# A gated sequence layer on 8 cores: the squares' products placed behind the gate convolution, and the scan run over sums of four tokens

## The chip, the cores and the metric

The program runs on the 8 cores of one Trainium2 chip, each core on one sequence of a batch of 8, without traffic between cores. The time is the device time in microseconds (us) of the slowest core. TensorE (PE) multiplies matrices, VectorE (DVE) and ScalarE (ACT) work element by element, GpSimd (POOL) does small jobs, SyncE (SP) issues most of the DMAs. PEld is TensorE's loading of weights.

## What is computed

The layer is an adaptive-layernorm block: an attention-like part with running sums over the tokens, then a quantised feed-forward part. The change touches the first part. Cut to what matters (K = 32 heads of H = 32 channels, M = 4 angles, b = 8, l = 4096, D = 1024):

```python
z = causal_depthwise_conv4(x @ in_proj_w) + conv_b
x_val = z[..., :D].reshape(b, l, K, H)
x_gate = silu(z[..., D:2 * D])
p_w = exp(clip(score_scale * z[..., -K:], -20, 20)) * time_weight
phi = x_val[..., None] * theta
poly = w[0] + w[1] * x5 - w[2] * x5 ** 2            # x5 = x_val[..., None]
num_re = cumsum(p_w * poly * cos(phi), axis=tokens)
num_im = cumsum(p_w * poly * sin(phi), axis=tokens)
den = cumsum(p_w, axis=tokens)
re, im = num_re / max(den, 1e-4), num_im / max(den, 1e-4)
mean_sq = (sum(re ** 2) + sum(im ** 2)) / (2 * H * M)     # per head
y = re * rsqrt(mean_sq + 1e-5) * norm @ W_re + im * rsqrt(...) * norm @ W_im
x = x + ga * ((y * x_gate) @ out_proj_w)
```

The feed-forward part (layer norm, quantised weights and activations, gelu, two projections) is the same before and after.

## The kernel before, in words

After a setup of some 200 us, stage A goes through 8 tiles of T = 512 tokens (t = 0 to 7), and in each through 8 groups of 128 channels (oc = 0 to 7); G = 8t + oc numbers the 64 groups. The feed-forward stage comes behind it, from about 1440 us on.

Every engine has its own program in stage A, written out by hand: a loop over steps g = -3 to NG + 8 (`a_tensor`, `a_vector`, `a_scalar`, `a_gpsimd`, `a_sync`) in which each step does pieces of several groups, and engines wait for each other by semaphores (`v_scan`, `a_sq`, `p_w` and so on, counted up by one a group). An engine runs its instructions strictly in the order written. In step g (t and oc are those of g):

- TensorE: `ap_w(g-1)`: 16 products psYa<-SC and psYa<-So (L949, L952), the output projection of the running sums, then `p_wm`; in the same function, behind a wait for the squares `a_sq`, 8 products psQ<-sq (L959), the sums of squares per head, then `p_w`. `ap_gc(g+2)`: the gate's convolution, psZg<-zg,dg (L927). `ap_z(g+3)` (L910, psZv), `ap_zg(g+3)` (L919, psZg), `ap_rp(g+2)` (L937, psRp: p_w spread over the channels, from pw_sb read with stride 2). In oc 2 and 3 also `ap_sr` (L972), in oc 4 to 7 two `ap_o` (L982, the layer's output), in oc 4 `ap_zs` (L901).
- VectorE: `av_r(g+1)` (L648), `av_conv(g+2)` (L656, three), `av_scan(g)`: the product SC<-SC,g_bf (L678), the sum of even and odd tokens into psm (L684), the scan So<-mask,psm (L690), then the even tokens' running sums (L694). Then in oc 0 to 3 `av_xn` (L609), in oc 2 and 3 four `av_u` (L717), `av_poly(g+2)`: the pol product (L666, waits for ScalarE's pol) and g_bf (L669, waits for psRp), `av_yg(g-1)` (L702), in oc 5 and 6 `av_pw` and `av_den`, in oc 0 `av_sarg` (L710).
- ScalarE: `aa_sincos(g+1)` (L802, L805), in oc 1 `aa_s`, in oc 6 `aa_pw` (L841), in oc 5, 6, 7, 0 two `aa_po` (L860), `aa_gate(g+2)` (L794, waits for L927), `aa_phi(g+2)` (L815, four, and pol, L821), in oc 5 `aa_zs`, `aa_z(g+3)` (L781, L782 and, from psZg, L788), in oc 7, 0, 1, 2 `aa_stat` (L758, L761), in oc 7 `aa_dd`, last `aa_sq(g)` (L831 from So, L834 from SC). Where the function of the tables changes, a table load of 1.28 us stands before it.
- GpSimd: `ag_halo(g+3)`, which `av_conv` and `ap_gc` wait for, `ag_carry(g)` behind the scan, and in oc 7 to 2 the chain of small layer norm instructions `ag_ln` (L557 to L579), which `av_xn` waits for.

In SC, So, cv, gate and the tensors made from them the 512 tokens of a group lie sorted: 256 even ones, then 256 odd ones. SC holds 8 such rows (4 cosines, 4 sines) a partition. The scan runs over sums of an even and the next odd token, with a carried value in front of each of the 8 rows (SL = 258 columns a row), so its outputs are the running sums of the odd tokens; adding the scan's previous output to an even token's value gives the even one's. Each of `ap_w`'s two loops makes 256 columns. `sub_rows` undoes the sorting when the layer's output is stored. sq, psRp and phi have one buffer each, SC, So, cv and psYa two.

Of the kernel before, what the change touches and what calls it, by code (L numbers as in the profile page):

```python
# [7 lines left out]
F32 = mybir.dt.float32  # L8
# [5 lines left out]
ALU = mybir.AluOpType  # L14
# [10 lines left out]
K = 32  # L25
# [13 lines left out]
def build_nc(L=4096):  # L39
    T = 512  # L40
    SL = 258
# [40 lines left out]
    with contextlib.ExitStack() as S0:  # L82
# [252 lines left out]
        with contextlib.ExitStack() as SA:  # L335
# [17 lines left out]
            dD_sb = [pwdd[K:2 * K, :], srdd[K:2 * K, :]]  # L353
            dcarry = sb("dcarry", (K, 1), F32, SA)
# [23 lines left out]
            def dei(ap2):  # L378
                return ap2.rearrange("p (j r) -> p r j", r=2)

            def two(ap2):
                return ap2.rearrange("p (r j) -> p r j", r=2)
# [291 lines left out]
            def av_scan(e, G):  # L674
# [100 lines left out]
            def aa_z(e, G):  # L775
# [6 lines left out]
                e.activation(out=two(cv_sb[b][:]), in_=dei(psZv[:]),  # L782
# [26 lines left out]
            def aa_phi(e, G):  # L809
# [4 lines left out]
                for m in range(MM_):  # L814
                    i = e.activation(out=phi[:, m * T:(m + 1) * T], in_=cv_sb[b][:],  # L815
# [5 lines left out]
                e.activation(out=pol[:], in_=cv_sb[b][:], func=AF.Identity,  # L821
                             scale=col(w012, 2), bias=col(w012, 1)).then_inc(a_pol, 1)

            def aa_sq(e, G):
# [6 lines left out]
                e.activation(out=sqv[:, :, 256:512], in_=seg(So[b])[:, :, 1:257],  # L831
                             func=AF.Square)
                e.wait_ge(v_even, G + 1)
                e.activation(out=sqv[:, :, 0:256], in_=sc[:, :, 0:256], func=AF.Square).then_inc(a_sq, 1)  # L834

            def aa_pw(e, t):
# [4 lines left out]
                e.activation(out=pw_sb, in_=cs_sb[:], func=AF.Exp).then_inc(a_pw, 1)  # L841
# [89 lines left out]
            def ap_rp(e, G):  # L931
# [742 lines left out]
```

## Time and profile before

| | |
|---|---|
| median of 3 runs | 2559.46 us (2558.1 to 2562.17) |
| the profiled execution | 2559.64 us |
| its span on the slowest core (core 3) | 2558.1 us |
| spans of the 8 cores | 2547.6 to 2558.1 us |
| PE busy | 2041.5 us (80%) |
| DVE busy | 1947.8 us (76%) |
| ACT busy | 1422.5 us (56%) |
| POOL busy | 798.6 us (31%) |
| scans in stage A | 64, first start 238.7 us, last start 1388.0 us |

The span is the time from the first to the last instruction of a core. Busy times are averages over stages of different kinds; what counts for a change in stage A is the table of stretches, the lists of who waited for whom, and the instructions in order of time, all of core 3.

### The profile page before, as it was taken

To read this page: it belongs to the slowest core of one execution; us is meant where nothing else is said; L and a number is where in the kernel's file an instruction comes from. 1 tells how busy PE (TensorE), PEld (TensorE's weight loads), DVE (VectorE), ACT (ScalarE), POOL (GpSimd) and SP (SyncE) were. 2 spreads that over 40 slices of the span, in tenths; PEclk is the share of its full clock that TensorE was granted. 3 is DMA by queue.
4 is the path that set the end of the run, shared out by engine and by line. 5 is a ranking of instruction groups with operands and counts; after the bars stand their busy time and mean duration, and the time that the engine had idled before them with its cause. 6 is when DMAs were issued, how large, how long until landed. Compare 5 with 4: busy or idle time off the path is not lost.

```text
span 2558.1 us, 30731 instructions; the slowest of 8 cores (2547.6 to 2558.1 us)
## 1 busy us (share of the span) xinstructions
PE 2041.5 (80%) x8370; PEld 881.4 (34%) x8370; DVE 1947.8 (76%) x2028; ACT 1422.5 (56%) x1614; POOL 798.6 (31%) x1538
## 2 busy tenths in 40 slices
PE   5827777979888797988987400289999999999998
PEld 0202333434334343433433100134444444444443
DVE  0135897988989888898897268978888888888883
ACT  0026787888988888888886144433333343343331
POOL 0023525142242516233000000244444444444441
PEclk9768888989999898989999655589999999999999
DMA  9731202222121211111101576034434434534442
GB/s 242 262 96 36 58 9 51 50 51 54 47 59 33 59 50 51 54 47 42 38 25 33 161 258 235 4 79 113 110 92 111 116 91 107 120 92 103 116 91 62
DMA packets 250280, 224.45 MB, mean 88 GB/s; under 512 B 205896, under 2 KB 206025, under 8 KB 245886
## 3 DMA queue, kind: packets, MB, share of 16 engines
q1 hardware_dynamic: 247054, 211.08, 31.2%
q0 software_dynamic: 3056, 11.40, 2.1%
q8 instruction: 69, 1.13, 0.2%
q14 instruction: 101, 0.83, 0.1%
HBM read 144.12 MB, written 33.57 MB: 69 GB/s over the span
## 4 chain that ended last, share of the span: by engine, by line
PE 53%; DVE 16%; ACT 8%; DVEq 6%; DMA 6%; issue 6%; ACTq 2%; SPq 2%; POOLq 1%; POOL 0%
PE psO L1499 17%; PE psH L1484 17%; PE psZg L927 6%; DVE So L690 5%; PE psQ L959 4%; DVE SC L678 2%; ACT sq L834 2%; DMA wst<-w1T 2%; PE psX L972 2%; DVE cv L656 2%; ACT phi L815 2%; DVEq L667 2%; DMA wmh<-wmod 1%; PE psR L311 1%; PE psX L982 1%
## 5 line engine op out<-in xcount | busy, mean ns | idle before, releaser
L1484 PE MATMUL psH<-w1q,q1f 128*128 128x512 bf16 x2048 | 454.9, 383 | 64.1 <-ACTq L1460 35.1
L1499 PE MATMUL psO<-w2q,q2f 128*128 128x512 bf16 x2048 | 448.5, 380 | 7.1 <-DMA q2f<-q2h 7.1
L1458 ACT ACTIVATE h_act<-psH 128x1024 bf16<-128x1024 f32 x128 | 131.1, 1024 | 534.6 <-DVEq L1380 529.8
L1484 PEld LDWEIGHTS psH<-w1q,q1f 128*128 128x128 bf16 x2048 | 202.3, 99 | 311.4 <-issue 75.0
L690 DVE TENSOR_TENSOR_SCAN So<-mask,psm 128x2063 bf16<-128x2063 bf16 x64 | 285.4, 4459 | 14.0 <-issue 13.8
L1499 PEld LDWEIGHTS psO<-w2q,q2f 128*128 128x128 bf16 x2048 | 200.3, 98 | 250.3 <-issue 9.2
L927 PE MATMUL psZg<-zg,dg 128*128 128x512 f32 x512 | 257.9, 649 | 12.9 <-POOLq L542 9.6
L959 PE MATMUL psQ<-sq,gs_sb 128*32 128x512 bf16 x512 | 152.9, 452 | 132.5 <-ACT sq L834 132.5
L538 POOL COPY zv<-halo 128x3 f32<-128x3 f32 x64 | 23.1, 361 | 688.9 <-ACT zg L788 688.4
L1376 DVE SCALAR_TENSOR_TENSOR psH<-psH,cB,b1B 128x1024 f32<-128x1024 f32 x128 | 164.9, 1288 | 24.8 <-issue 15.9
L1384 DVE TENSOR_REDUCE cB<-h_act 128x1 f32<-128x1024 bf16 x128 | 156.1, 1220 | 24.1 <-issue 24.1
L815 ACT ACTIVATE phi<-cv,th_sb 128x512 int32<-128x512 f32 x256 | 162.9, 710 | 0.0
L678 DVE TENSOR_TENSOR SC<-SC,g_bf 128x4096 bf16<-128x4096 bf16 x64 | 146.7, 2292 | 15.8 <-issue 15.3
L927 PEld LDWEIGHTS psZg<-zg,dg 128*128 128x128 f32 x512 | 101.4, 210 | 154.0 <-issue 154.0
L656 DVE SCALAR_TENSOR_TENSOR cv<-zv,wcv_sb,cv 128x512 f32<-128x512 f32 x192 | 144.4, 752 | 11.3 <-POOLq L542 1.4
L802 ACT ACTIVATE SC<-phi 128x2048 bf16<-128x2048 int16 x64 | 122.3, 1911 | 39.9 <-PE psYa L952 35.9
L1461 ACT ACTIVATE junk<-h_act 128x1024 bf16<-128x1024 bf16 x128 | 135.3, 1057 | 13.7 <-issue 1.1
L919 PE MATMUL psZg<-hbf,win 128*128 128x512 bf16 x512 | 123.6, 385 | 21.9 <-ACT gate L794 21.9
L831 ACT ACTIVATE sq<-So 128x2048 bf16<-128x2048 bf16 x64 | 122.4, 1913 | 17.2 <-DVEq L693 12.1
L982 PE MATMUL psX<-wout,gate 128*128 128x512 bf16 x512 | 124.0, 399 | 3.6 <-ACT po L860 2.7
L805 ACT ACTIVATE SC<-phi 128x2048 bf16<-128x2048 int16 x64 | 121.4, 1896 | 9.6 <-DVE phi L648 9.6
L1181 PE MATMUL psO<-qc,onesf 128*128 128x16 f32 x4 | 1.2, 370 | 154.2 <-DVE qc L1120 154.2
(194 smaller groups left out, 3476.6 us busy)
## 6 DMA issues: line engine op xcount, KB each, us to landing
wmh<-wmod SPq DMA_DIRECT2D x16, 1536.0 KB, 30.6
x_sb<-x SPq DMA_DIRECT2D x48, 512.0 KB, 4.3
dg<-gdiag SPq DMA_DIRECT2D x64, 256.0 KB, 3.9
xmid<-po SPq DMA_DIRECT2D x64, 256.0 KB, 3.0
wst<-w1T SPq DMA_DIRECT2D x16, 1024.0 KB, 5.5
wst<-w2T SPq DMA_DIRECT2D x16, 1024.0 KB, 6.1
pj<-xmid SPq DMA_DIRECT2D x32, 512.0 KB, 4.6
xs<-x SPq DMA_DIRECT2D x16, 512.0 KB, 3.5
```

Of the source, the lines that this page charges most:

```text
L656: e.scalar_tensor_tensor(out=two(cv_sb[b][:]), in0=dei(zv_sb[b][:, d:d + T]), scalar=wcv_sb[:, oc * 4 + d:oc * 4 + d + 1], in1=two(cv_sb[b ...
L678: e.tensor_tensor(out=sc, in0=sc, in1=g_bf[b][:].unsqueeze(1).broadcast_to([128, 8, T]), op=ALU.mult)
L690: e.tensor_tensor_scan(out=So[b][:, 0:8 * SL - 1], data0=mask[:, 1:8 * SL], data1=psm[:, 1:8 * SL], initial=0.0, op0=ALU.mult, op1=ALU.add)
L815: i = e.activation(out=phi[:, m * T:(m + 1) * T], in_=cv_sb[b][:], func=AF.Copy, scale=col(th_sb, oc * 4 + m))
L927: i = e.matmul(psZg[:], dg_sb[G % 2][:, d * 128:(d + 1) * 128], zg_sb[G % 2][:, d:d + T], start=(d == 0), stop=(d == 3))
L959: i = e.matmul(psQ[K:2 * K, :], gs_sb[:, oc * K:(oc + 1) * K], sq[:, k * T:(k + 1) * T], start=(oc == 0 and k == 0), stop=(oc == 7 and k = ...
L982: i = e.matmul(psX[q % 2][:], gate[(8 * t + j) % NGATE][:, s * 128:(s + 1) * 128], wout_bf[j][:, hf * 512:(hf + 1) * 512], start=(j == 0), ...
L1376: e.scalar_tensor_tensor(out=slot(u, p), in0=slot(u, p), scalar=col(cB[u % 4], 13), in1=b1B[:, p * D:(p + 1) * D], op0=ALU.mult, op1=ALU.add)
L1384: e.reduce_max(out=col(cB[u % 4], 28 + p), in_=h_act[:, p * D:(p + 1) * D], axis=AX, apply_absolute_value=True)
L1461: e.activation(out=junk[:], in_=h_act[:, p * D:(p + 1) * D], func=AF.Square, accum_out=col(cB[u % 4], 20 + p))
L1484: i = e.matmul(ph, q1f[:, fc * 128:(fc + 1) * 128], w1q[:, fc * FF + n0:fc * FF + n0 + 512], start=(fc == 0), stop=(fc == 7))
L1499: i = e.matmul(ph, q2f[:, fc * 128:(fc + 1) * 128], w2q[:, fc * D + nn * 512:fc * D + (nn + 1) * 512], start=(fc == 0), stop=(fc == 31))
```

## The change

On TensorE, psQ's products leave `ap_w` for a function of their own, `ap_q`, and `a_tensor` calls it behind `ap_gc(g+2)` and `ap_rp(g+2)`; `ap_rp` itself moves from behind `ap_zg` to behind `ap_gc`. `av_yg` waits for psYa's products alone.

The tokens are sorted in two stages: cv stays sorted by even and odd, and phi, pol and all that is made from them are sorted by the remainder of the token's number by 4 (R = 4, J = 128 tokens of each, SL = J + 2 = 130). `av_scan` adds pairs (block 0 to 1, block 2 to 3), then the two pairs to one sum of four, scans 8*130-1 = 1039 columns where it scanned 2063, adds the scan's previous output to blocks 0 and 1, and then block 1 to block 2. `ap_w` makes 384 columns from SC and 128 from So, and `aa_sq` squares in the same proportion. psRp's operand is a tensor of its own, pwq, made by a second Exp in `aa_pw`.

```diff
-    SL = 258
+    R = 4
+    J = T // R
+    SL = J + 2
...
+            pwq = sb("pwq", (K, T), F32, SA)
...
+            def eo_in(ap2):
+                return ap2.rearrange("p (j r) -> p r j", r=2)
+
+            def eo(ap2):
+                return ap2.rearrange("p (r j) -> p r j", r=2)
+
             def dei(ap2):
-                return ap2.rearrange("p (j r) -> p r j", r=2)
+                return ap2.rearrange("p (j r) -> p r j", r=R)
 
             def two(ap2):
-                return ap2.rearrange("p (r j) -> p r j", r=2)
+                return ap2.rearrange("p (r j) -> p r j", r=R)
+
+            def eo_q(ap2):
+                return ap2.rearrange("p (h j a) -> p a h j", h=2, a=2)
+
+            def quad(ap2):
+                return ap2.rearrange("p (a h j) -> p a h j", a=2, h=2)
...
-                r0 = t * T + (s % 2) * 256 + s // 2
-                return slice(r0, r0 + 255, 2)
+                r0 = t * T + s
+                return slice(r0, r0 + R * (J - 1) + 1, R)
...
-                e.tensor_tensor(out=pol[:], in0=cv_sb[b][:], in1=pol[:], op=ALU.mult)
+                e.tensor_tensor(out=quad(pol[:]), in0=eo_q(cv_sb[b][:]), in1=quad(pol[:]),
+                                op=ALU.mult)
...
+                pr = SC[b][:].rearrange("p (s a r j) -> p s a r j", s=8, a=2, r=2)
+                e.tensor_tensor(out=pr[:, :, :, 1, :], in0=pr[:, :, :, 0, :],
+                                in1=pr[:, :, :, 1, :], op=ALU.add)
+                e.drain()
                 if G:
                     e.wait_ge(g_car, G)
-                e.tensor_tensor(out=seg(psm)[:, :, 2:258], in0=sc[:, :, 0:256],
-                                in1=sc[:, :, 256:512], op=ALU.add)
+                e.tensor_tensor(out=seg(psm)[:, :, 2:2 + J], in0=sc[:, :, J:2 * J],
+                                in1=sc[:, :, 3 * J:4 * J], op=ALU.add)
...
-                e.tensor_tensor(out=sc[:, :, 0:256], in0=sc[:, :, 0:256],
-                                in1=seg(So[b])[:, :, 0:256], op=ALU.add) \
+                e.tensor_tensor(out=pr[:, :, 0, :, :], in0=pr[:, :, 0, :, :],
+                                in1=seg(So[b])[:, :, 0:J].unsqueeze(2)
+                                .broadcast_to([128, 8, 2, J]), op=ALU.add)
+                e.drain()
+                e.tensor_tensor(out=sc[:, :, 2 * J:3 * J], in0=sc[:, :, J:2 * J],
+                                in1=sc[:, :, 2 * J:3 * J], op=ALU.add) \
                     .then_inc(v_even, 1)
...
-                e.wait_ge(p_w, G + 1)
+                e.wait_ge(p_wm, G + 1)
...
-                    i = e.activation(out=phi[:, m * T:(m + 1) * T], in_=cv_sb[b][:],
+                    i = e.activation(out=quad(phi[:, m * T:(m + 1) * T]),
+                                     in_=eo_q(cv_sb[b][:]),
...
-                e.activation(out=sqv[:, :, 256:512], in_=seg(So[b])[:, :, 1:257],
+                e.activation(out=sqv[:, :, 3 * J:], in_=seg(So[b])[:, :, 1:1 + J],
                              func=AF.Square)
                 e.wait_ge(v_even, G + 1)
-                e.activation(out=sqv[:, :, 0:256], in_=sc[:, :, 0:256], func=AF.Square).then_inc(a_sq, 1)
+                e.activation(out=sqv[:, :, 0:3 * J], in_=sc[:, :, 0:3 * J],
+                             func=AF.Square).then_inc(a_sq, 1)
...
-                e.activation(out=pw_sb, in_=cs_sb[:], func=AF.Exp).then_inc(a_pw, 1)
+                e.activation(out=pw_sb, in_=cs_sb[:], func=AF.Exp)
+                e.activation(out=two(pwq[:]), in_=dei(cs_sb[:]),
+                             func=AF.Exp).then_inc(a_pw, 1)
...
-                         pw_sb.rearrange("p (j r) -> p r j", r=2),
+                         pwq[:],
...
-                    e.matmul(psYa[b][:, 0:256], bd_sb[:, k * 128:(k + 1) * 128],
-                             sc[:, k, 0:256], start=(k == 0), stop=(k == 7))
+                    e.matmul(psYa[b][:, 0:3 * J], bd_sb[:, k * 128:(k + 1) * 128],
+                             sc[:, k, 0:3 * J], start=(k == 0), stop=(k == 7))
                 for k in range(8):
-                    i = e.matmul(psYa[b][:, 256:512], bd_sb[:, k * 128:(k + 1) * 128],
-                                 so[:, k, 1:257], start=(k == 0), stop=(k == 7))
+                    i = e.matmul(psYa[b][:, 3 * J:], bd_sb[:, k * 128:(k + 1) * 128],
+                                 so[:, k, 1:1 + J], start=(k == 0), stop=(k == 7))
                 i.then_inc(p_wm, 1)
+
+            def ap_q(e, G):
+                oc = G % 8
                 e.wait_ge(a_sq, G + 1)
...
                         ap_gc(e, g + 2)
+                        ap_rp(e, g + 2)
+                    if 0 <= g - 1 < NG:
+                        ap_q(e, g - 1)
...
-                        if half_ == 0 and 0 <= g + 2 < NG:
-                            ap_rp(e, g + 2)
```

## Rows read from the trace of the kernel before

**Rows 1.** Stretches: start:end and length, then busy us (count) by engine, clock, DMA.
```profile
829.20:979.20 150.00, 127.83 (x490) 55.41 (x489) 130.84 (x110) 125.72 (x139) 54.62 (x86) 0.92 0.18 50
```
**Rows 2.** Waits of DVE, 382.8 to 1279.6 us: total us, times, longest us.
```profile
DVE pol L666 <- ACT pol L821: 18.0, 6, 3.8
DVE g_bf L669 <- PE psRp L937: 14.1, 11, 1.6
...
DVE xnbf L609 <- POOLq L579: 9.2, 9, 1.7
```
**Rows 3.** Waits of ACT, 382.8 to 1279.6 us.
```profile
ACT gate L794 <- PE psZg L927: 70.2, 35, 4.7
```
**Rows 4.** Waits of PE, 382.8 to 1279.6 us.
```profile
PE psQ L959 <- ACT sq L834: 100.6, 32, 6.4
```
**Rows 5.** PE in order of time, oc 1: start, us, instruction, idle before.
```profile
843.38 3.57 PE L959 MATMUL psQ<-sq,gs_sb 128*32 128x512 bf16 x8 [5.89 <-ACT sq L834]
```
**Rows 6.** PE in order of time, oc 6 and the start of oc 7.
```profile
935.52 1.89 PE L959 MATMUL psQ<-sq,gs_sb 128*32 128x512 bf16 x8 [0.86 <-ACT sq L834]
937.34 3.70 PE L927 MATMUL psZg<-zg,dg 128*128 128x512 f32 x8
...
945.71 2.40 PE L919 MATMUL psZg<-hbf,win 128*128 128x512 bf16 x8 [2.95 <-ACT gate L794]
...
955.33 1.04 PE L949 MATMUL psYa<-SC,bd_sb 128*128 128x256 bf16 x8
```
**Rows 7.** DVE in order of time, oc 4.
```profile
905.33 2.29 DVE L678 TENSOR_TENSOR SC<-SC,g_bf 128x4096 bf16<-128x4096 bf16 x1 [0.23 <-issue]
907.76 1.23 DVE L684 TENSOR_TENSOR psm<-SC 128x2048 bf16<-128x2048 bf16 x1
909.20 4.46 DVE L690 TENSOR_TENSOR_SCAN So<-mask,psm 128x2063 bf16<-128x2063 bf16 x1 [0.21 <-issue]
913.77 1.24 DVE L694 TENSOR_TENSOR SC<-SC,So 128x2048 bf16<-128x2048 bf16 x1
914.94 0.68 DVE L666 TENSOR_TENSOR pol<-cv,pol 128x512 f32<-128x512 f32 x1
```
**Rows 8.** Groups of DVE, 382.8 to 1279.6 us: busy us, mean ns, idle before.
```profile
L690 DVE TENSOR_TENSOR_SCAN So<-mask,psm 128x2063 bf16<-128x2063 bf16 x49 | 218.5, 4459 | 11.1 <-issue 11.1
L678 DVE TENSOR_TENSOR SC<-SC,g_bf 128x4096 bf16<-128x4096 bf16 x48 | 110.0, 2292 | 12.1 <-issue 11.9 <-ACT SC L805 0.2
...
L694 DVE TENSOR_TENSOR SC<-SC,So 128x2048 bf16<-128x2048 bf16 x48 | 58.8, 1226 | 5.7
```
**Rows 9.** Groups of ACT, 382.8 to 1279.6 us.
```profile
L815 ACT ACTIVATE phi<-cv,th_sb 128x512 int32<-128x512 f32 x192 | 122.2, 710 | 0.0
L805 ACT ACTIVATE SC<-phi 128x2048 bf16<-128x2048 int16 x49 | 92.9, 1897 | 7.3 <-DVE phi L648 7.3
...
L794 ACT ACTIVATE gate<-psZg,cbv_sb 128x512 bf16<-128x512 f32 x49 | 33.7, 688 | 70.4 <-PE psZg L927 70.2
...
L758 ACT ACTIVATE xnbf<-x_sb 128x1024 bf16<-128x1024 f32 x23 | 24.6, 1069 | 0.0
```
**Rows 10.** ACT in order of time, oc 6 and oc 7.
```profile
941.99 0.63 ACT L841 ACTIVATE pwdd<-cs 32x512 f32<-32x512 f32 x1
...
957.41 1.91 ACT L802 ACTIVATE SC<-phi 128x2048 bf16<-128x2048 int16 x1 [3.22 <-PE psYa L952]
...
962.88 0.69 ACT L794 ACTIVATE gate<-psZg,cbv_sb 128x512 bf16<-128x512 f32 x1 [0.49 <-PE psZg L927]
```
**Rows 11.** POOL in order of time, oc 0.
```profile
829.41 4.35 POOL L576 TENSOR_SCALAR lnc<-lnc 128x1 f32<-128x1 f32 x1 [0.17 <-issue]
```
**Rows 12.** DVE in order of time, oc 1.
```profile
856.71 0.69 DVE L666 TENSOR_TENSOR pol<-cv,pol 128x512 f32<-128x512 f32 x1 [3.15 <-ACT pol L821]
```
**Rows 13.** ACT in order of time, oc 0 and oc 1.
```profile
831.22 0.69 ACT L794 ACTIVATE gate<-psZg,cbv_sb 128x512 bf16<-128x512 f32 x1 [0.75 <-PE psZg L927]
...
851.23 1.28 ACT L794 ACT_TABLE_LOAD   x1 [1.57 <-PE psZg L927]
```

More of the change, by code:

```diff
@@ L546, in ag_carry @@
                 e.wait_ge(v_scan, G + 1)
-                e.tensor_copy(out=car[:, 8 * oc:8 * oc + 8], in_=seg(So[G % 2])[:, :, 256])
+                e.tensor_copy(out=car[:, 8 * oc:8 * oc + 8], in_=seg(So[G % 2])[:, :, J])
                 n = (oc + 1) % 8
@@ L656, in av_conv @@
                     e.scalar_tensor_tensor(
-                        out=two(cv_sb[b][:]), in0=dei(zv_sb[b][:, d:d + T]),
+                        out=eo(cv_sb[b][:]), in0=eo_in(zv_sb[b][:, d:d + T]),
                         scalar=wcv_sb[:, oc * 4 + d:oc * 4 + d + 1],
-                        in1=two(cv_sb[b][:]), op0=ALU.mult, op1=ALU.add)
+                        in1=eo(cv_sb[b][:]), op0=ALU.mult, op1=ALU.add)
                     e.drain()
@@ L781, in aa_z @@
                 e.copy(out=zv_sb[b][:, 3:3 + T], in_=psZv[:])
-                e.activation(out=two(cv_sb[b][:]), in_=dei(psZv[:]),
+                e.activation(out=eo(cv_sb[b][:]), in_=eo_in(psZv[:]),
                              func=AF.Identity, scale=wcv_sb[:, oc * 4 + 3:oc * 4 + 4],
@@ L820, in aa_phi @@
                     e.wait_ge(v_poly, G)
-                e.activation(out=pol[:], in_=cv_sb[b][:], func=AF.Identity,
+                e.activation(out=quad(pol[:]), in_=eo_q(cv_sb[b][:]),
+                             func=AF.Identity,
                              scale=col(w012, 2), bias=col(w012, 1)).then_inc(a_pol, 1)
@@ L937, in ap_rp @@
                 e.matmul(psRp[:], sel_sb[:, oc * 128:(oc + 1) * 128],
-                         pw_sb.rearrange("p (j r) -> p r j", r=2),
+                         pwq[:],
                          start=True, stop=True).then_inc(p_rp, 1)
             def ap_w(e, G):
-                b, oc = G % 2, G % 8
+                b = G % 2
                 sc = SC[b][:].rearrange("p (s n) -> p s n", s=8)
```

## The prediction

> **What bounds the kernel now.** I read the span first, beside the table: 2558.1 us on the slowest core, 2559.64 for that execution as a whole, 2559.46 the median of the runs; what is subtracted from one can be subtracted from the other. The change touches only stage A, some 1150 of these us: 64 groups in 8 tiles, one scan a group. Then the table of stretches for one tile (oc 0 to oc 0 of the next): 150.0 us, of which DVE is busy 130.8, PE 127.8, ACT 125.7 [rows 1]. Three engines are within about 5 us of each other, so busy shares decide nothing; the waits do. Over the six steady tiles (382.8 to 1279.6 us: 896.8 us for 48 groups, 18.7 a group) VectorE waits for other engines 18.0 + 14.1 + 9.2 = 41.3 us, 6.9 a tile [rows 2]; ScalarE waits 70.2 us for the gate convolution [rows 3], TensorE 100.6 us for the squares [rows 4]. So VectorE is the bound nearly everywhere: the rest of its idle time is the gaps between its own instructions. The other two wait for each other in a ring: squares (ACT), psQ (PE), gate convolution (PE), gate, phi and pol (ACT). A row of it at its worst: behind 5.89 us of standing still psQ took 3.57 us where it takes 1.89 elsewhere [rows 5, 6]; the mean granted clock of the tile is 0.92 [rows 1].
>
> **VectorE's own work per group.** Start to start, in a group in which it waits for nobody [rows 7]: SC 905.33, psm 907.76, scan 909.20, even add 913.77, pol 914.94. From psm to pol that is 7.18 us. A bf16 tensor_tensor took 2.292 us for 4096 elements and 1.226 for 2048 [rows 8]: 0.521 ns an element and 0.16 us fixed, so 1024 cost 0.69. The scan took 4.459 us for 2063; with the same fixed 0.16 that is 2.084 ns an element, and 8*130-1 = 1039 elements cost 2.33. After the change stand here: pair add (2048) 1.23 + 0.14 gap, quad add (1024) 0.69 + 0.21, scan 2.33 + 0.12, prefix into blocks 0 and 1 (2048) 1.23 + 0.14, block 2 (1024) 0.69 - 0.08 (no drain behind it) = 6.70 us. The gaps are those of [rows 7]. Saved: **0.48 us a group, 30.6 in 64 groups**, all on the bounding engine. Bounds: with 0.1 more for each of two extra drains 0.28; if the fixed part is smaller on short ones, 0.6.
> The Trainium skill ("VectorE: DVE Perf Modes", Rules for kernel authors) advises fewer instructions, since the pipeline drains between all of them; this change adds two. The rows agree in kind, 0.16 us fixed and 0.14 of gap for each, and that is in the sum; without it the saving would be 1.08 a group.
> The new views cut the operands into 16 runs of 128 and repeat So's row twice. SC<-SC,g_bf already repeats an operand eight times and has the best rate of the three; L694 has 8 runs of 256, and both fit 0.16 us fixed and 0.521 ns an element [rows 8], so I take no charge for runs. Upper bound for each 2048 add: the 1.03 ns an element of the fp32 product L666 (0.68 us for 512 [rows 7]), +1.05 us (a rival, below).
>
> **Operations with one answer.** phi, pol and the pol product now read cv with stride 2. ScalarE: psZg read with stride 2 and written in halves (gate) 0.688 us, phi, contiguous, 0.710 [rows 9]: nothing; the other bound is a doubling, 0.5 us each, which no row comes near. VectorE reads zv with that stride in L656 already; nothing. The squares keep 4096 elements in two instructions: from 1.069 us (1024) and 1.897 (2048) [rows 9] 0.81 ns an element, so 1.07 + 2.73 against 3.81; nothing. But the second starts only behind the last add, 2.3 us after the scan (1.2 before) while the first is over after 1.1: if ScalarE is early it stands 1.2 us. It arrives late in the bounding steps, so nothing there. ap_w issues 8 products of 384 and 8 of 128 columns instead of 16 of 256, eight of which took 1.04 us [rows 6]: bounds 0 and +0.5 (eight of 128 columns as slow as eight of 256, beside eight of 384 at half as much again); I take 0.2. An extra Exp of 0.63 us a tile [rows 10] on ScalarE, counted below. Stores to xmid: same sizes, other rows; nothing, SP's queue keeps its order. av_yg waits for ap_w's products alone: it is behind av_poly, where these are long done; nothing.
> The Trainium skill ("SBUF — State Buffer", Door 1: The DMA port swizzle) says that full rate in SBUF wants two or more accesses to a 16-byte line, and that PSUM's lines have 8 bytes. It would speak against the stride 4 of the gate's read. In this trace ScalarE's stride-2 read of psZg, one element a line already, took 0.688 against 0.710 for a contiguous one, so it does not show there (rival 4).
>
> **The new order on TensorE.** It is now w(g-1), gc(g+2), rp(g+2), q(g-1), z(g+3), zg(g+3). Who was behind q and no longer is: gc and so ScalarE's gate, and rp. Who is behind gc and rp now: q, z, zg. The squares of group g-1 have the time of gc (3.70 us, [rows 6]) and rp (about 1) to finish. Step by step through a tile:
> - *oc 2 to 6.* psRp was awaited 14.1 us in 11 places [rows 2], always in steps 2 and 3, because rp stood behind psX and zg: 2.35 us a tile, gone. LayerNorm's POOL chain: 9.2 us, 1.5 a tile. POOL's small instructions stop while VectorE runs an instruction of two SBUF inputs (L576, one element wide, took 4.35 us beside a scan [rows 11]); a shorter scan and more gaps let the chain end about 1.1 us earlier: gain 1.1. Five groups' own work: 2.4. Sum 5.8. TensorE's step in oc 4 is its longest (two ap_o and zs), but VectorE's oc 5 is long too, by av_pw, and lets it catch up. What is late next is VectorE itself.
> - *oc 6 to pol of oc 1.* Here ScalarE is the longer one (layer statistics in four steps, two table loads and the Exp or Ln pair in oc 6 and 1). VectorE waits 3.15 us for pol at oc 1 [rows 12] and 18.0 us in six tiles [rows 2]. So VectorE's saving in these three groups buys nothing; only ScalarE's chain counts. Its waits for psZg, 0.49, 0.75 and 1.57 us [rows 10, 13], vanish: 2.8. Against that: rp(next tile) now waits in oc 6 for the Exp (ended 942.62 [rows 10]; 943.2 with the second one) with z, zg, both ap_o and ap_w queued behind it. TensorE would be ready at about 938.4 (ap_w was over 0.86 before 935.52, then gc 3.70): 4.8 us of standing, where it stood 0.86 + 2.95 before [rows 6]; ap_w comes 0.7 to 1.2 us later than its 955.33, and ScalarE's sincos stands for it (957.41, behind 3.22 us of wait already [rows 10]). And z behind q makes the copies 0.3 us later, and ap_w costs 0.2. Net gain 1.5; bounds: 0 if the clock stays at 1.2 GHz up to ap_w, 3.8 if it stays at 2.4.
> Per tile 5.8 + 1.5 = **7.3 us**, bounds 4.7 (0 for the second part, 1.1 less in the first) and 10.7 (all 6.9 of waits and 8 x 0.48).
>
> **Sum.** Six tiles 43.8; tile 0, with 8.2 us of waits of the same kinds, 7; tile 7, without waits for pol or psRp, 8 x 0.48 = 3.8: 54.6 us. 2559.6 - 54.6 = **2505 us**. By the bounds: 6 x 4.7 + 4 + 3 = 35 gives 2525, 6 x 10.7 + 12 + 4 = 80 gives 2480.
>
> **Rivals.**
> 1. *Everything that stands on VectorE's path goes*: ScalarE and TensorE keep up, 2480 us. For it: they have 22 to 24 us a tile less work than the tile is long. Against: ScalarE's four heavy steps in a row.
> 2. *The wait for the squares becomes a wait for the Exp*: rp in oc 6 holds TensorE, it goes cold, and pol comes late in oc 7 and 0 as well; or the later squares hold it. Then only the own work and part of psRp are won: about 30 us, 2530. For it: 4.8 us of standing is near the 5.89 behind which psQ was slow [rows 5]. Against: it is one step in eight.
> 3. *Slower: the adds over 128-element runs fall to 1.03 ns an element.* The pair add and the prefix add then cost +1.05 us each, 2 x 64 x 1.05 = 134 on the bound: 2505 + 134 = 2639; one of them alone (the prefix, with its repeated row) 67: 2572. The point: a group wins 54.6/64 = 0.85 us; above that much extra per group it is slower. Against: [rows 8], one slope with and without repetition.
> 4. *ScalarE pays for the gate's stride of 4*: 0.5 us a group, of which VectorE sees what falls into oc 7 to 1 and a part of the rest, 1.5 to 2.5 us a tile: about 2518. Against: 0.688 beside 0.710 [rows 9].
> 5. *It does not do what it says*: the path is one that neither VectorE nor the ring sets, within 5 us of 2559. Only the thin drain gaps speak for it.
>
> **How the numbers follow.** Forecast (2488 to 2525) 0.57; rival 1, 0.10; rival 2, 0.14; rival 3, 0.11; rival 4, 0.03; rival 5, 0.05. Range 2480 to 2540: it takes in the forecast, rival 1 to its end, 2 and 4, and leaves out 3 and 5. Within 0.2% (5 us) is about what a measurement of this kernel can tell from no change. Faster by more: 0.57 + 0.10 + 0.14 + 0.03 = 0.84, less 0.01 for rival 2's far end: 0.83; same 0.06; slower 0.11.
>
> **What the profile after would show.** Scan 2.33 us, adds of 1.23 and 0.69 us, DVE busy about 6.2 a group for these five; psRp's wait 0; ACT's wait for psZg at L794 under 2 us a tile; PE's wait for the squares under 30 us in the six tiles; a new wait of PE at rp of some 5 us once a tile; DVE's wait for pol at oc 1 still near 3 us; tile length about 142 us. Wrong if: an add reads 2.3 us, phi over 0.8, or TensorE's granted clock falls below 0.90 in the steady tiles.

## The result, and the profile after

| | before | changed |
|---|---|---|
| median | 2558.78 us (2555.86 to 2562.17, 4 runs) | 2520.67 us (2514.84 to 2524.79, 4 runs) |
| the profiled execution | 2559.64 us | 2523.03 us |
| ratio to before, 95% interval | | 0.9849 [0.9824, 0.9874] |

38 us faster where 55 were forecast; inside the range of 2480 to 2540. In some executions the cores of one die show a lower granted clock and are slower, so ratios compare fast executions only and the stage of the experiments is read on the cores with a granted clock of 0.898 or more; the ratios of r1, e5 and r5 still hold a die that ran about 1% slower and are less sharp.

The page of the changed kernel: span and busy times, and from the chain that ended last the shares by line. In the chain stands a transfer that the chain before did not list, dg<-gdiag with 2%.

```profile
span 2521.5 us, 30847 instructions; the slowest of 8 cores (2502.3 to 2521.5 us)
...
PE 2012.3 (80%) x8222; PEld 861.1 (34%) x8370; DVE 1902.9 (75%) x2156; ACT 1444.4 (57%) x1622; POOL 796.3 (32%) x1538
...
PE psO L1532 18%; PE psH L1517 17%; ACTq L831 4%; PE psZg L956 3%; DMA wst<-w1T 3%; ACT phi L839 3%; ACT sq L860 2%; DMA dg<-gdiag 2%; PE psX L1014 2%; PE psQ L991 2%; DMA wmh<-wmod 2%; DVEq L1175 1%; PE psZv L939 1%; PE psR L313 1%; DVE So L710 1%
```

Groups of VectorE and ScalarE in the six steady tiles after the change, 369.8 to 1241.5 us of core 2 (columns as in [rows 8]):

```profile
L710 DVE TENSOR_TENSOR_SCAN So<-mask,psm 128x1039 bf16<-128x1039 bf16 x48 | 111.6, 2325 | 11.2 <-issue 11.2
...
L699 DVE TENSOR_TENSOR SC<-SC 128x2048 bf16<-128x2048 bf16 x48 | 58.8, 1226 | 3.6
...
L714 DVE TENSOR_TENSOR SC<-SC,So 128x2048 bf16<-128x2048 bf16 x48 | 58.8, 1225 | 6.0 <-issue 0.5
...
L704 DVE TENSOR_TENSOR psm<-SC 128x1024 bf16<-128x1024 bf16 x48 | 33.3, 695 | 6.9
L718 DVE TENSOR_TENSOR SC<-SC 128x1024 bf16<-128x1024 bf16 x48 | 33.2, 693 | 3.6
```
```profile
L839 ACT ACTIVATE phi<-cv,th_sb 128x512 int32<-128x512 f32 x192 | 130.6, 761 | 0.0
...
L818 ACT ACTIVATE gate<-psZg,cbv_sb 128x512 bf16<-128x512 f32 x49 | 33.9, 693 | 21.3 <-PE psZg L956 18.9 <-issue 1.9
```

Every duration on VectorE is the one worked out: scan 2.325 (2.33), adds 1.226, 1.225, 0.695 and 0.693 (1.23, 1.23, 0.69, 0.69). Runs of 128 and the repeated row cost nothing, so rival 3 is out. phi, against [rows 9], went from 0.710 to 0.761: a stride of 8 bytes costs ScalarE 0.05 us, four times a group. The gate, read from psZg with a stride of 16 bytes, took 0.693 against 0.688: nothing. The second Exp of `aa_pw` is another matter. Both work on 32 rows of 512 fp32 elements of cs, the first reads them in sequence, the second with a stride of 16 bytes:

```profile
L869 ACT ACTIVATE pwq<-cs 32x512 f32<-32x512 f32 x6 | 6.6, 1107 | 0.0
L868 ACT ACTIVATE pwdd<-cs 32x512 f32<-32x512 f32 x6 | 3.8, 629 | 0.1
```

The prediction had 0.63 us for it; it took 1.11.

The waits of the same stretch (columns as in [rows 2]), TensorE's, ScalarE's, VectorE's and those of SP's queue:

```profile
PE psZg L956 <- DMA dg<-gdiag: 76.1, 20, 6.9
PE psRp L966 <- ACT pwq L869: 25.5, 6, 4.4
```
```profile
ACT SC L826 <- PE psYa L981: 28.5, 16, 3.4
ACT zg L812 <- PE psZg L948: 19.4, 19, 2.4
ACT gate L818 <- PE psZg L956: 18.9, 6, 7.0
ACT zv L805 <- PE psZv L939: 8.6, 11, 2.0
```
```profile
DVE pol L681 <- ACT pol L846: 32.3, 20, 2.7
...
DVE xnbf L624 <- POOLq L594: 3.2, 9, 0.4
```
```profile
SPq L501 <- DVE xnbf L624: 430.6, 24, 46.7
```

Read them against [rows 2, 3, 4]. TensorE's 100.6 us of waiting for the squares are gone from the list. In their place stand 25.5 us for the Exp, which were forecast, and 76.1 us for dg, the 256 KB of matrices that the gate convolution multiplies with, which were not. Before, that wait was 3.2 us in the six steady tiles:

```profile
PE psZg L927 <- DMA dg<-gdiag: 3.2, 4, 1.3
```

On VectorE the 14.1 us for psRp are gone and the layer norm's 9.2 are 3.2, but the wait for pol rose from 18.0 to 32.3, 20 times where it was 6.

How the wait comes about, in order of time at oc 0 of tile 3: VectorE, SP's queue, TensorE.

```profile
666.98 0.69 DVE L718 TENSOR_TENSOR SC<-SC 128x1024 bf16<-128x1024 bf16 x1
668.02 0.81 DVE L624 TENSOR_SCALAR xnbf<-x_sb,lnc 128x1024 bf16<-128x1024 f32 x1 [0.36 <-POOLq L594]
```
```profile
669.02 1.24 SPq L507 DMA_TRANSPOSE hbf<-xnbf  x1
670.36 0.53 SPq L512 DMA_DIRECT2D x_sb<-x  x1
670.98 0.39 SPq L534 DMA_DIRECT2D logtw<-iotaD  x1
671.46 0.38 SPq L495 DMA_DIRECT2D dg<-gdiag  x1
```
```profile
669.33 0.63 PE L981 MATMUL psYa<-So,bd_sb 128*128 128x128 bf16 x8
676.83 2.05 PE L956 MATMUL psZg<-zg,dg 128*128 128x512 f32 x2 [6.87 <-DMA dg<-gdiag]
```

SP issues its DMAs strictly in the order of its own program. In a step with a transpose that order is a_turn, a_row, (logtw,) a_diag, and a_turn waits for VectorE's xn, which VectorE makes behind the last add. So dg leaves at 671.46, and from its issue to its landing dg takes 4.1 us in the median of these tiles; ap_w, which needs the same last add, is over at 669.96, and the convolution would now follow it at once. The kernel before has the same order in SP's queue: at oc 0 it issued dg at 838.34 and the convolution started at 846.9, behind 5.89 us of waiting for the squares and 3.57 us of psQ [rows 5]. Those hid the transfer.

```profile
838.34 0.37 SPq L480 DMA_DIRECT2D dg<-gdiag  x1
```

The time by parts, profiled executions (core 3 before, core 2 after): first scan to the start of the steady tiles 144.1 and 137.1 us; six steady tiles 896.8 and 871.7, so 4.2 a tile where 7.3 were forecast; the last tile's scans 108.4 and 105.1; up to the first scan 238.7 and 232.7; behind the last 1170.1 and 1174.9. The first and the last part of these are no gain or loss of the change: within one execution the cores differ in them by as much (first scan of the changed kernel between 232.7 and 238.3 us).

### The profile page after: what moved, and what is told of

Read it like the earlier page. It is cut to its first block, busy times and chain, and to the rows that moved or that the text cites. A ratio compares the mean times of both kernels' runs of the same rounds, so it can differ in the third digit from the quotient of the medians.

```text
span 2521.5 us, 30847 instructions; the slowest of 8 cores (2502.3 to 2521.5 us)
## 1 busy us (share of the span) xinstructions
PE 2012.3 (80%) x8222; PEld 861.1 (34%) x8370; DVE 1902.9 (75%) x2156; ACT 1444.4 (57%) x1622; POOL 796.3 (32%) x1538
## 4 chain that ended last, share of the span: by engine, by line
PE 50%; DVE 11%; ACT 10%; DMA 8%; ACTq 6%; issue 6%; DVEq 4%; SPq 2%; POOLq 2%; POOL 1%
PE psO L1532 18%; PE psH L1517 17%; ACTq L831 4%; PE psZg L956 3%; DMA wst<-w1T 3%; ACT phi L839 3%; ACT sq L860 2%; DMA dg<-gdiag 2%; PE psX L1014 2%; PE psQ L991 2%; DMA wmh<-wmod 2%; DVEq L1175 1%; PE psZv L939 1%; PE psR L313 1%; DVE So L710 1%
## 5 line engine op out<-in xcount | busy, mean ns | idle before, releaser
L1491 ACT ACTIVATE h_act<-psH 128x1024 bf16<-128x1024 f32 x128 | 131.0, 1023 | 534.1 <-DVEq L1413 529.0
L956 PE MATMUL psZg<-zg,dg 128*128 128x512 f32 x512 | 274.7, 686 | 103.5 <-DMA dg<-gdiag 89.8
L956 PEld LDWEIGHTS psZg<-zg,dg 128*128 128x128 f32 x512 | 107.4, 221 | 225.1 <-issue 225.1
L860 ACT ACTIVATE sq<-SC 128x3072 bf16<-128x3072 bf16 x64 | 176.1, 2751 | 2.1 <-DVE SC L718 2.1
L839 ACT ACTIVATE phi<-cv,th_sb 128x512 int32<-128x512 f32 x256 | 174.0, 760 | 0.0
L710 DVE TENSOR_TENSOR_SCAN So<-mask,psm 128x1039 bf16<-128x1039 bf16 x64 | 148.8, 2325 | 14.2 <-issue 14.1
L671 DVE SCALAR_TENSOR_TENSOR cv<-zv,wcv_sb,cv 128x512 f32<-128x512 f32 x192 | 144.7, 753 | 17.7 <-POOLq L557 7.9
L826 ACT ACTIVATE SC<-phi 128x2048 bf16<-128x2048 int16 x64 | 122.3, 1911 | 38.9 <-PE psYa L981 34.6
L991 PE MATMUL psQ<-sq,gs_sb 128*32 128x512 bf16 x512 | 132.7, 406 | 2.5 <-ACT sq L860 2.5
L1153 DVE TENSOR_REDUCE qc<-wst 128x1 f32<-128x2048 f32 x32 | 73.1, 2283 | 67.6 <-DMA wst<-w1T 67.4
L313 PE MATMUL psR<-wmh,siluc 128*1 128x512 f32 x192 | 95.3, 656 | 35.0 <-DMA wmh<-wmod 34.9
```

The source lines that it names most:

```text
L671: e.scalar_tensor_tensor(out=eo(cv_sb[b][:]), in0=eo_in(zv_sb[b][:, d:d + T]), scalar=wcv_sb[:, oc * 4 + d:oc * 4 + d + 1], in1=eo(cv_sb[b ...
L710: e.tensor_tensor_scan(out=So[b][:, 0:8 * SL - 1], data0=mask[:, 1:8 * SL], data1=psm[:, 1:8 * SL], initial=0.0, op0=ALU.mult, op1=ALU.add)
L839: i = e.activation(out=quad(phi[:, m * T:(m + 1) * T]), in_=eo_q(cv_sb[b][:]), func=AF.Copy, scale=col(th_sb, oc * 4 + m))
L860: e.activation(out=sqv[:, :, 0:3 * J], in_=sc[:, :, 0:3 * J], func=AF.Square).then_inc(a_sq, 1)
L956: i = e.matmul(psZg[:], dg_sb[G % 2][:, d * 128:(d + 1) * 128], zg_sb[G % 2][:, d:d + T], start=(d == 0), stop=(d == 3))
L991: i = e.matmul(psQ[K:2 * K, :], gs_sb[:, oc * K:(oc + 1) * K], sq[:, k * T:(k + 1) * T], start=(oc == 0 and k == 0), stop=(oc == 7 and k = ...
```

## The experiments

To keep setup and feed-forward out, I take for each kernel the stretch from the first scan to the last on every core (the view of the scan's line gives both starts), and of the cores named above the median. It is called the stage below.

| kernel | ratio to before, interval | stage, us | cores |
|---|---|---|---|
| before | | 1141.3 | 7 |
| changed | 0.9849 [0.9824, 0.9874] | 1107.5 | 8 |
| r0_changed | 0.9850 [0.9816, 0.9883] | 1107.8 | 8 |
| e1_dg_first | 0.9768 [0.9749, 0.9788] | 1089.3 | 8 |
| e2_order_only | 0.9915 [0.9893, 0.9938] | 1122.3 | 3 |
| e3_quad_only | 0.9985 [0.9973, 0.9997] | 1142.2 | 6 |
| e4_order_dg_first | 0.9888 [0.9870, 0.9906] | 1110.2 | 5 |
| e5_contiguous_phi | 0.9813 [0.9797, 0.9830] | 1082.8 | 4 |
| e6_exp_first | 0.9756 [0.9736, 0.9776] | 1075.9 | 8 |
| e7_one_stage | 0.9982 [0.9969, 0.9996] | 1135.8 | 2 |
| r1_dg_first | 0.9823 [0.9787, 0.9859] | 1090.0 | 4 |
| r5_contiguous_phi | 0.9797 [0.9774, 0.9820] | 1082.6 | 6 |
| r6_exp_first | 0.9750 [0.9734, 0.9767] | 1074.4 | 8 |
| e8_rp_late | 0.9793 [0.9774, 0.9812] | 1088.4 | 7 |

This median repeats within 2 us; single cores of one execution differ by up to 10 us (changed: 1104.3 to 1113.9). The theory after the two traces: the late dg holds the pace. Its rival: ScalarE does, by its strided reads and the Exp, and the dg wait only fills time that TensorE has to spare.

**The changed kernel again**, beside the next three.

> The changed kernel once more, beside the next three on the same chip: 2515 to 2525 us, TensorE waiting about 70 us for dg in the six steady tiles.

Stage 1107.8 against 1107.5 and practically the same ratio, dg waited for 69.0 us; the median time, 2529.48 us, lies above the range given.

**dg issued first.**

```diff
+                    if 2 <= g + 3 < NG:
+                        a_diag(e, g + 3)
                     if oc <= 3 and 0 <= t and t + 1 < NT:
                         u = 4 * (t + 1) + oc
                         a_turn(e, u)
...
-                    if 2 <= g + 3 < NG:
-                        a_diag(e, g + 3)
                     tp, k = divmod(g - 13, 8)
```

> The changed kernel with a_diag(g+3) issued first in SP's step, ahead of a_turn, which waits for VectorE's xn. Theory (the DMA of the gate convolution's matrices, issued behind a_turn, is late since the convolution no longer stands behind the squares): TensorE's wait for dg falls from 76 us to under 10, VectorE's wait for pol from 32 to about 20, and the time by 8 to 15 us against the changed kernel. Rival (ScalarE's slower strided reads and the wait for the Exp set the pace): the wait for dg goes all the same, and the time stays within 4 us.

TensorE's and VectorE's waits from 370 to 1250 us:

```profile
PE psRp L966 <- ACT pwq L869: 32.6, 6, 6.0
PE psZg L948 <- ACT gate L818: 30.6, 13, 4.7
PE psX L1004 <- DVE gate L741: 17.3, 12, 1.9
PE psZg L956 <- POOLq L557: 16.8, 11, 2.8
```
```profile
DVE pol L681 <- ACT pol L846: 21.5, 16, 2.7
```

The wait for dg is no longer in the list; the stage is 18.5 us shorter and the ratio fell from 0.9850 to 0.9768, intervals apart, more than the theory's 8 to 15. The theory stands: the transfer took back a third of what the change gives. The same move would have been nothing in the kernel before, by its 3.2 us of such waits; I did not run that on the order before.

**The order alone**, on the kernel before: ap_q split off, ap_gc, ap_rp, ap_q in a_tensor, av_yg behind p_wm.

> The kernel before with the new order alone (ap_q and ap_rp behind ap_gc, av_yg behind psYa), scan over pairs as before. By the prediction's terms without VectorE's own work 24 us faster than before; theory: 10 to 16 us faster, since the wait for dg (60 us or more in the six tiles) takes a part back. Rival: 24 or more, then the missing part lies in the scan over four.

**The scan over four alone**, on the changed kernel (`av_yg` waits for p_w again, too):

```diff
                         ap_w(e, g - 1)
+                        ap_q(e, g - 1)
                     if 0 <= g + 2 < NG:
                         ap_gc(e, g + 2)
-                        ap_rp(e, g + 2)
-                    if 0 <= g - 1 < NG:
-                        ap_q(e, g - 1)
...
+                        if half_ == 0 and 0 <= g + 2 < NG:
+                            ap_rp(e, g + 2)
```

> The changed kernel with ap_q back in its old place behind ap_w and ap_rp behind ap_zg: the scan over sums of four alone. By the prediction 0.48 us a group on VectorE where it sets the pace: 20 to 31 us faster than before. Theory: ScalarE's strided reads (0.25 us a group) take some back where ScalarE sets the pace: 15 to 22 us. TensorE's wait for dg under 10 us in the six tiles, its wait for the squares near 100 us.

**The order and dg first**, scan over pairs: both edits above on the kernel before.

> The kernel before with the new order and with a_diag issued first, scan over pairs as before. Together with the order alone (2545) and the two kernels with the scan over four (2521 and 2506) it makes a square. Theory (late dg holds a pace that VectorE's work otherwise sets): 10 to 15 us faster than the order alone, 2530 to 2536, and the scan over four is worth 25 to 30 us beside it. Rival (the wait for dg only matters once VectorE is shorter): within 5 us of 2545.

With the changed kernel and e1 these make a table of two scans and three orders, the stage in us:

| | order before | new order | new order, dg first |
|---|---|---|---|
| scan over pairs | 1141.3 | 1122.3 | 1110.2 |
| scan over four | 1142.2 | 1107.5 | 1089.3 |
| worth of the scan over four | -0.9 | 14.8 | 20.9 |

Here both my expectations for the single halves missed, and for e4 the second one: dg first took 12 us off the order alone, as the theory had it, but beside it the scan over four is worth 20.9 us of the stage and not 25 to 30. The order alone gave 0.85% where theory said 10 to 16 us: 22 by the ratio, 19 by the stage. The scan alone gave nothing in the stage and 0.15% of the time, where even the theory had 15 to 22 us. The late dg costs 12 us beside the long VectorE program and 18 beside the short one.

Nothing in all is not nothing in each step. From one scan's start to the next, in us, mean of the six steady tiles on one core each (core 4; the order alone core 3):

| step from the scan of | before | scan over four alone | order alone | changed | changed, dg first |
|---|---|---|---|---|---|
| oc 0 | 17.8 | 19.0 | 17.5 | 18.3 | 18.3 |
| oc 1 | 18.4 | 20.2 | 17.7 | 18.8 | 18.6 |
| oc 2 | 22.4 | 22.2 | 20.7 | 19.0 | 18.8 |
| oc 3 | 19.7 | 19.9 | 19.1 | 18.6 | 18.4 |
| oc 4 | 15.9 | 15.2 | 16.0 | 15.3 | 15.2 |
| oc 5 | 19.9 | 19.3 | 20.2 | 20.4 | 19.3 |
| oc 6 | 18.3 | 18.0 | 18.3 | 18.2 | 18.2 |
| oc 7 | 15.9 | 15.4 | 15.9 | 15.3 | 15.3 |
| a steady tile | 148.3 | 149.1 | 145.5 | 143.8 | 142.1 |
| tile 0 | 142.9 | 142.6 | 141.0 | 139.5 | 131.0 |
| tile 7, seven steps | 108.4 | 104.9 | 108.3 | 105.6 | 105.5 |

The scans at oc 1, 2, 4 and 5 of tile 3, core 4, before and in e3:

```profile
697.84 4.46 DVE L690 TENSOR_TENSOR_SCAN So<-mask,psm 128x2063 bf16<-128x2063 bf16 x1 [0.21 <-issue]
714.43 4.46 DVE L690 TENSOR_TENSOR_SCAN So<-mask,psm 128x2063 bf16<-128x2063 bf16 x1 [0.21 <-issue]
...
756.76 4.46 DVE L690 TENSOR_TENSOR_SCAN So<-mask,psm 128x2063 bf16<-128x2063 bf16 x1 [0.21 <-issue]
772.56 4.46 DVE L690 TENSOR_TENSOR_SCAN So<-mask,psm 128x2063 bf16<-128x2063 bf16 x1 [0.21 <-issue]
```
```profile
696.37 2.33 DVE L710 TENSOR_TENSOR_SCAN So<-mask,psm 128x1039 bf16<-128x1039 bf16 x1 [0.21 <-issue]
716.42 2.33 DVE L710 TENSOR_TENSOR_SCAN So<-mask,psm 128x1039 bf16<-128x1039 bf16 x1 [0.21 <-issue]
...
758.38 2.33 DVE L710 TENSOR_TENSOR_SCAN So<-mask,psm 128x1039 bf16<-128x1039 bf16 x1 [0.21 <-issue]
773.57 2.33 DVE L710 TENSOR_TENSOR_SCAN So<-mask,psm 128x1039 bf16<-128x1039 bf16 x1 [0.21 <-issue]
```

In the order before, VectorE's work did set the pace in oc 4, 5 and 7 and in tile 7: there the scan over four alone takes 0.5 to 0.7 us off a step and 3.5 us off the tile. In oc 0 and 1 the steps became 1.2 and 1.8 us longer, and that ate the gain. In the new order oc 4 and 7 gain the same (oc 5 only with dg first), oc 2 and 3 gain as well (19.0 and 18.6 where the order alone has 20.7 and 19.1), and the loss in oc 0 and 1 is about 2 us a tile.

What lengthens oc 0 and 1 in e3? VectorE's list from 370 to 1250 us reads

```profile
DVE pol L681 <- ACT pol L846: 37.8, 16, 4.6
DVE g_bf L685 <- PE psRp L966: 17.9, 15, 1.5
...
DVE gate L741 <- PE psX L1004: 10.2, 12, 1.7
DVE xnbf L624 <- POOLq L594: 2.8, 8, 0.4
```

and TensorE's

```profile
PE psQ L991 <- ACT sq L860: 120.4, 32, 6.6
```

that is 68.7 us of VectorE's waits where the kernel before had 43.0 ([rows 2] and one line more):

```profile
DVE gate L717 <- PE psX L972: 1.7, 7, 0.5
```

26 more, about what 47 groups x 0.48 = 23 us of saved work come to, and TensorE waits 20 us longer for the squares. On core 4 the wait for the squares in oc 0 is 6.2 us on the mean of the six tiles where it was 3.6, and psQ behind it takes 3.57 where it took 2.99. So in these steps the ring of squares, psQ, convolution and gate held the pace. Into it the scan over four brings more work of ScalarE, phi's and pol's strides (0.25 us a group) and once a tile the second Exp (1.11 us); a run of the scan over four in the old order without these was not made, so how the 3 us of oc 0 and 1 divide stays open.

**Reads without a stride** in phi and ScalarE's pol:

```diff
-                    i = e.activation(out=quad(phi[:, m * T:(m + 1) * T]),
-                                     in_=eo_q(cv_sb[b][:]),
+                    i = e.activation(out=phi[:, m * T:(m + 1) * T],
+                                     in_=cv_sb[b][:],
...
-                e.activation(out=quad(pol[:]), in_=eo_q(cv_sb[b][:]),
+                e.activation(out=pol[:], in_=cv_sb[b][:],
```

> The changed kernel with a_diag first, and phi and ScalarE's pol read and written without a stride: their tokens then stay sorted by even and odd beside psRp, SC and pol's other factor sorted by four, so the sums mix tokens; only the time is meant. phi falls from 0.76 to 0.71 us, 0.25 us less a group on ScalarE. Theory: 4 to 12 us faster than with the stride, since ScalarE sets the pace from oc 6 to oc 1. Rival: nothing, within 3 us.

> With phi and ScalarE's pol read and written without a stride, again (the sums mix tokens; only the time is meant). Theory: ScalarE's 0.25 us a group for the strides are worth 4 to 8 us, 0.972 to 0.976 of before. Rival: nothing, the same ratio as the kernel with a_diag first.

phi took 0.715 us, pol 0.814 where it took 0.858. The stage is 1082.8 and 1082.6 against 1089.3 and 1090.0: 7 us, inside the theory's 4 to 12. By the ratios (0.9797 against 0.9823, intervals overlapping) it can't be told, so this verdict rests on the stage: every core that it is read on lies between 1082.3 and 1086.2 in e5 and r5, and between 1088.9 and 1092.4 in e1 and r1. The ratios of r5 and r1 lie above what was expected of them (0.972 to 0.976 and 0.975 to 0.979).

**The Exp ahead of the sines** in oc 6, on ScalarE:

```diff
+                    if oc == 6 and t + 1 < NT:
+                        aa_pw(e, t + 1)
                     if 0 <= g + 1 < NG:
                         aa_sincos(e, g + 1)
                     if oc == 1 and 1 <= t <= NT:
                         aa_s(e, t - 1)
-                    if oc == 6 and t + 1 < NT:
-                        aa_pw(e, t + 1)
```

> The changed kernel with a_diag first and, in oc 6, aa_pw ahead of aa_sincos on ScalarE: the Exp that psRp of the next tile waits for is ready 3 us earlier. Theory: TensorE's wait for pwq falls from 32 us to under 15 in the six tiles, and the time by 5 to 10 us. Rival: ScalarE then waits itself, for VectorE's cs, by about 1.5 us a tile, and the time stays within 3 us.

> The changed kernel with a_diag first, again, as the measure for the next three on the same chip: 0.975 to 0.979 of the kernel before.

> With a_diag first and the Exp of oc 6 ahead of the sines, again. Theory: 10 to 18 us faster than with a_diag first alone, 0.970 to 0.973 of before, with TensorE's wait for pwq near 10 us in the six tiles. Rival: within 4 us.

TensorE's and ScalarE's waits, 370 to 1230 us:

```profile
PE psRp L966 <- ACT pwq L869: 10.2, 6, 2.1
```
```profile
ACT L868 <- DVEq L643: 9.0, 6, 1.9
```

The wait for the Exp fell from 32.6 to 10.2 us; ScalarE waits 9.0 us for VectorE in exchange. The stage is 13.4 and 15.6 us shorter than with dg first alone. By the ratios alone it would not be settled: r6's 0.9750 and e1's 0.9768 overlap, and r6 missed its 0.970 to 0.973. By the stage the rival is out, and e6's 5 to 10 was small. Part of the price of the wait are slow products behind it. In the changed kernel psQ, which takes 1.90 us elsewhere, took 3.10 there:

```profile
774.29 1.53 PE L966 MATMUL psRp<-pwq,sel_sb 32*128 32x512 f32 x2 [4.24 <-ACT pwq L869]
775.75 3.10 PE L991 MATMUL psQ<-sq,gs_sb 128*32 128x512 bf16 x8
```

The granted clock was 0.66 on the mean from 774 to 779 us, between its two levels of 1.2 and 2.4 GHz, and 1.00 from 779 to 790 us.

This is the fastest version: 0.9750 [0.9734, 0.9767] of the kernel before, about 1% below the changed one.

**ap_rp behind ap_zg again**, with dg first and ap_q still behind ap_gc:

```diff
-                        ap_rp(e, g + 2)
...
+                        if half_ == 0 and 0 <= g + 2 < NG:
+                            ap_rp(e, g + 2)
```

> The changed kernel with a_diag first and ap_rp back behind ap_zg, ap_q still behind ap_gc. The prediction put 2.35 us a tile on psRp standing early and took back 0.7 to 1.2 for the wait for the Exp. Theory (the early wait for the Exp costs more than the early psRp gives): TensorE's wait for pwq gone, VectorE's wait for psRp back at no more than 8 us in the six tiles, and 5 to 12 us faster than with a_diag first. Rival (psRp must be early): 5 us or more slower.

VectorE's wait for psRp from 370 to 1230 us:

```profile
DVE g_bf L685 <- PE psRp L966: 7.6, 12, 1.5
```

The waits went as the theory says (TensorE's for pwq gone, VectorE's for psRp 7.6 us), but not the time: stage 1088.4 against 1089.3 and 1090.0, its cores between 1085.2 and 1095.7. Neither theory nor rival: within what can be told here, the early psRp is worth what the early wait for the Exp costs.

**Sorting by four in one stage**: the convolution and cv through two/dei, phi, pol and the pol product contiguous, dg first.

```diff
-                        out=eo(cv_sb[b][:]), in0=eo_in(zv_sb[b][:, d:d + T]),
+                        out=two(cv_sb[b][:]), in0=dei(zv_sb[b][:, d:d + T]),
...
-                e.activation(out=eo(cv_sb[b][:]), in_=eo_in(psZv[:]),
+                e.activation(out=two(cv_sb[b][:]), in_=dei(psZv[:]),
```

> The changed kernel with a_diag first, and the tokens sorted by four in one stage: VectorE's convolution and ScalarE's cv read with a stride of 16 bytes, and phi, pol and the pol product without any. If a stride of 4 costs VectorE nothing (as a stride of 2 does), L671 stays at 0.754 us, phi falls to 0.71 and the time is that of the kernel with contiguous phi. If it costs, the three convolution instructions grow, 0.1 us each being 0.3 a group on VectorE, and the time rises by up to 10 us for each 0.05 us; the two-stage sorting then has a reason.

Groups of VectorE and ScalarE, 370 to 1230 us:

```profile
L671 DVE SCALAR_TENSOR_TENSOR cv<-zv,wcv_sb,cv 128x512 f32<-128x512 f32 x140 | 162.4, 1160 | 8.0 <-POOLq L557 0.7 <-issue 0.4
```
```profile
L839 ACT ACTIVATE phi<-cv,th_sb 128x512 int32<-128x512 f32 x184 | 117.4, 716 | 2.4 <-DVEq L676 2.4
...
L806 ACT ACTIVATE cv<-psZv,cbv_sb,wcv_sb 128x512 f32<-128x512 f32 x46 | 35.9, 780 | 0.0
```

In e1, with 8 bytes, the first of these was

```profile
L671 DVE SCALAR_TENSOR_TENSOR cv<-zv,wcv_sb,cv 128x512 f32<-128x512 f32 x149 | 111.9, 751 | 8.7 <-POOLq L557 1.0 <-issue 0.4
```

The convolution's instruction went from 0.751 to 1.160 us, 1.2 us more a group on VectorE, and the stage to 1135.8: 46.5 us above e1, and 53 above e5, which has phi without a stride as well. A stride of 16 bytes in fp32 is charged on VectorE, one of 8 bytes is not. ScalarE's read of psZv in PSUM with 16 bytes (0.780) is not.

## Why the prediction was right in its range, and where it was wrong

*VectorE's own work, 0.48 us a group.* Right as a duration: the five instructions took 6.16 us a group, forecast about 6.2. "All on the bounding engine" is the step that fell for the kernel before: the scan alone took 0.5 to 0.7 us off the steps of oc 4, 5 and 7, and made those of oc 0 and 1 longer by 3.0 us a tile, -0.9 us of the stage in all. With the new order the 30.6 us are worth 14.8, with dg in time 20.9. The view that misled was the sum of VectorE's waits (6.9 us a tile): a small sum over a tile doesn't say that its work sets the pace in every step.

*The two parts of the tile.* By the steps of the table, oc 2 to 6 had 96.2 us before, 91.4 in the changed kernel and 89.9 with dg first: 4.8 and 6.3 us won where the prediction had 5.8. Oc 7 to 1 had 52.1, 52.4 and 52.2: nothing won where it had 1.5. So the first part was about right and the second, "net gain 1.5", is the term that did not come, with dg or without: ScalarE's wait for the convolution fell from 70.2 to 18.9 us, but its strides and the wait for the Exp took its place; with dg first and one of the two taken away, oc 7 to 1 is shorter (51.4 us in e5, 49.8 in r6, core 4). ScalarE's wait at the gate was 3.2 us a tile where under 2 were forecast, and the steady tile was 145.3 us long on the slowest core where about 142 were forecast; TensorE's granted clock there was 0.92 to 0.94, above the 0.90 named as a sign of being wrong.

*The new order.* "Who was behind q and no longer is: gc and so ScalarE's gate, and rp" listed what waits behind the squares, and not what had been hidden there: the transfer of dg. The prediction's only words on that queue, "SP's queue keeps its order", were said of the stores; dg has no term in the sum at all, and that is what cost the most. SP's order was kept, and gc moved ahead past it. The price is 18.2 to 18.5 us of the stage. With it taken away the stage fell by 52.0 us (1141.3 to 1089.3), where the sum said 54.6; that near agreement is partly luck: tile 0 gave 11.9 where 7 were forecast, and the six steady tiles 37 where 43.8 were.

*psRp.* Forecast 2.35 us a tile back. VectorE's wait for it went to nothing, but the early place of ap_rp is worth nothing in all (stage 1088.4 without it, 1089.3 and 1090.0 with it): what it gives it pays at the Exp.

*The wait for the Exp.* Forecast 5 us of standing in oc 6, measured 25.5/6 = 4.2, although the second Exp, put at 0.63 us, took 1.11. Its price was put at 0.7 to 1.2 us a tile; e6 measured 14.5 us of the stage, 2.1 for each of the seven tiles. It is the mechanism of rival 2, at 14.5 us where the rival had 25. psQ's row shows 1.2 us of slow products behind the wait; how much of the 2.1 is the lower clock, how much the longer Exp and how much the later work was not taken apart.

*ScalarE's strides.* Put at nothing from the gate's row; phi grew by 0.05 us, and contiguous reads are worth 7 us of the stage. The nearest row was one that reads PSUM, and phi reads SBUF. Rival 4 (the gate's stride of 16 bytes) is out, 0.693 against 0.688.
The Trainium skill ("SBUF — State Buffer", Door 1: The DMA port swizzle), which the prediction weighed, wants two or more accesses to each 16-byte line of SBUF for the full rate. By that rule, VectorE's fp32 convolution is free at a stride of 8 bytes and charged at 16, and the rows agree: 0.751 and 1.160 us. ScalarE's rows in SBUF go the same way: 8 bytes cost phi 0.05 us, near nothing, and 16 bytes cost the second Exp 0.48 (1.107 against 0.629). PSUM's lines have 8 bytes by that section of the Trainium skill. ScalarE's reads of PSUM took the same at 8 and at 16 bytes (0.688 and 0.693, 0.778 and 0.780), so no charge for the wider stride shows there.

*POOL, ap_w, squares, stores.* The layer norm's wait fell by 1.0 us a tile (forecast 1.1). ap_w: at 656.01, 657.31 and 657.78 us two sets of eight and the next instruction started, 1.77 us; before, the same three starts were 955.33 [rows 6], 956.20 and 957.19, 1.86 us. The 128-column products cost nothing, where 0.2 was taken. sq took 2.750 and 1.058, 3.81 together, as forecast.

*Rival 1* (2480 us) did not come. The fastest version, with two more edits, took about 2498 us in r6, with phi's strides still in it.

## What to carry to other kernels

When an instruction is moved ahead of a wait, list the DMAs that it consumes and ask when they are issued and behind what: the wait that is taken away may be all that covered them, and the queue that issues them may wait for a third engine. Shortening the busiest engine is worth something only in the steps where it is the last to finish, and the new form may lengthen the steps where two others hand work to each other; compare step by step, not over the sum. Try the two halves of such a change in both orders, for they don't add. And the price of a short wait of TensorE has to be measured: here it was about twice what the prediction had reckoned.

## What was not expected of the hardware

An fp32 read with a stride of 16 bytes raised a 512-element instruction of VectorE from 0.751 to 1.160 us, (1.160 - 0.751)/512 = 0.80 ns an element, where 8 bytes cost nothing. On ScalarE an SBUF read of 8 bytes' stride cost 0.05 us in 512 elements (0.761 against 0.715 without), one of 16 bytes 0.48 us (1.107 against 0.629), and PSUM reads of 16 bytes' stride nothing over 8 (0.780 against 0.778). A scan over 1039 columns kept to the line through 2063 columns and a fixed 0.16 us: 2.325 us.
